# Resampling products in 32-by-64 and 64-by-32 tiles of the TensorE array, with filters without zero blocks

**Profiler page.** The page is one execution under the profiler, slowest core; times in us unless marked ns, Lnnn a source line. Parts: engine busy times, 40 slices in busy tenths (PEclk is TensorE's granted clock), DMA queues, the critical chain, the costliest instruction groups (busy, mean ns, idle before and its releaser), DMA issues.

```text
span 637.8 us, 7735 instructions; the slowest of 8 cores (621.0 to 637.8 us)
## 1 busy us (share of the span) xinstructions
PE 537.8 (84%) x3024; PEld 258.1 (40%) x3024; DVE 442.2 (69%) x661; ACT 213.7 (34%) x371; POOL 243.0 (38%) x117
## 2 busy tenths in 40 slices
PE   3996977999888997959996967798689989884995
PEld 1554453455333453324452423453334323362441
DVE  0567659657778598785987588878726869773575
ACT  1220100345433443634421344344455531123031
POOL 5000200178484277592374227536645840000000
PEclk9997765688676887988997987899679999978899
DMA  8200350170000440000620000000000000000001
GB/s 249 90 2 4 77 122 0 27 172 2 1 1 2 98 101 1 2 1 2 136 62 0 2 0 1 1 1 1 0 3 0 0 2 21 13 33 0 1 0 67
DMA packets 10069, 20.61 MB, mean 32 GB/s; under 512 B 2288, under 2 KB 3184, under 8 KB 10032
## 3 DMA queue, kind: packets, MB, share of 16 engines
q1 hardware_dynamic: 9024, 18.06, 11.1%
q10 hardware_dynamic: 720, 1.26, 0.9%
q0 software_dynamic: 288, 0.79, 0.6%
HBM read 5.36 MB, written 2.10 MB: 12 GB/s over the span
## 4 chain that ended last, share of the span: by engine, by line
PE 54%; DVE 27%; issue 11%; DMA 3%; ACT 3%; ACTq 0%; POOL 0%; POOLq 0%; DVEq 0%
PE ps L1061 17%; PE ps L1088 9%; PE ps L1128 8%; PE ps L1109 7%; DVE mxh L712 7%; DVE total L735 4%; PE ps L1328 3%; DVE att L737 3%; PE ps L1139 2%; DVE st L592 2%; PE ps L1318 2%; DMA ident<-in_ident 1%; PE ps L1222 1%; DMA ks<-lo 1%; DVE k L835 1%
## 5 line engine op out<-in xcount | busy, mean ns | idle before, releaser
L517 POOL TENSOR_TENSOR acc<-acc,prob 128x1024 f32<-128x1024 f32 x80 | 189.5, 2389 | 69.3 <-ACT prob L960 69.2
L960 ACT ACTIVATE prob<-ps 128x512 f32<-128x512 f32 x256 | 141.5, 595 | 202.5 <-PE ps L1088 202.2
L712 DVE TENSOR_REDUCE mxh<-ps 128x1 f32<-128x512 f32 x256 | 161.5, 681 | 37.5 <-PE ps L1109 37.0
L1109 PE MATMUL ps<-ks,qs 96*128 96x512 f32 x256 | 121.2, 496 | 39.4 <-DVE mxh L712 35.3
L1088 PE MATMUL ps<-qs,ks 97*128 97x512 f32 x256 | 131.7, 526 | 8.5 <-ACT prob L960 8.2
L513 POOL TENSOR_TENSOR acc<-prob 128x1024 f32<-128x1024 f32 x16 | 37.9, 2374 | 138.0 <-ACT prob L960 137.9
L1088 PEld LDWEIGHTS ps<-qs,ks 97*128 97x128 f32 x256 | 54.4, 215 | 84.8 <-ACT prob L960 50.0
L1109 PEld LDWEIGHTS ps<-ks,qs 96*128 96x128 f32 x256 | 59.3, 233 | 68.3 <-DVE mxh L712 53.1
L1128 PE MATMUL ps<-prob,vo 128*32 128x512 f32 x512 | 81.8, 717 | 0.9 <-ACT prob L960 0.9
L526 POOL TENSOR_TENSOR rstd<-gve,minus_half 128x2 f32<-128x2 f32 x6 | 4.2, 699 | 122.5 <-DVE gve L619 122.5
L1061 PE MATMUL ps<-xn,wqk 128*128 128x512 f32 x64 | 37.4, 727 | 2.1 <-DVE xn L637 1.1
(11 more groups left out here) (142 smaller groups left out, 566.0 us busy)
## 6 DMA issues: line engine op xcount, KB each, us to landing
qs<-hi SPq DMA_DIRECT2D x28, 128.0 KB, 2.4
ks<-hi SPq DMA_DIRECT2D x28, 128.0 KB, 2.4
stream<-in_x SPq DMA_DIRECT2D x4, 512.0 KB, 9.8
out<-xn SPq DMA_DIRECT2D x4, 512.0 KB, 2.9
qs<-lo SPq DMA_DIRECT2D x14, 128.0 KB, 2.4
ks<-lo SPq DMA_DIRECT2D x14, 128.0 KB, 2.4
wqk<-in_wqk SPq DMA_DIRECT2D x1, 512.0 KB, 8.5
wkv<-in_wkv SPq DMA_DIRECT2D x1, 512.0 KB, 10.3
```

What stands on the lines that cost most here:

```text
L517: pool.tensor_tensor(acc[:, heads, :], acc[:, heads, :], prob[:, now, heads, :], ALU.add)\
L712: dve.tensor_reduce(mxh[:, k, e:e + 1], ps[:, max_bank(b, at), :], AX_X, ALU.max, negate=True).then_inc(max_ok.sem, 1)
L960: act.activation(prob[:, at % PROBS, h, :], ps[:, k % 2, :], ACT.Exp).then_inc(p_ok.sem, 1)
L1109: pe.matmul(ps[:, max_bank(b, k), :], qs[0:STACK, u, head, (s // 2) * P:(s // 2 + 1) * P], ks[0:STACK, (u // 2) * Q4 + head, e * HALF:(e + ...
```

**Timings so far.**

| | before |
|---|---|
| median time (lowest to highest) | 652.86 us (645.03 to 655.12) |
| span of the profiled execution, slowest of 8 cores | 637.8 us |
| PE busy (matmul) | 537.8 us, 84% |
| VectorE (DVE) busy | 442.2 us, 69% |
| ScalarE (ACT) busy | 213.7 us, 34% |
| GpSimd (POOL) busy | 243.0 us, 38% |
| granted TensorE clock, mean of the eight cores | 0.857 to 0.893 |

**Task.**

```python
# x: (16, 256, 32, 32) float32; four blocks, each fed by the one before
x = _L0_conv_ref(x, ...)   # attention between rows of each channel's 32x32 plane, 1x1 convolutions
x = _L1_conv_ref(x, ...)   # group norm, 8-head attention over 1024 positions, projection, residual
x = _L2_conv_ref(x, ...)   # group norm, linear attention, group norm, gelu, 1x1 convolution
x = _L3_conv_ref(x, ...)   # bias, resampling up, leaky relu, resampling down

def _fir1d(x, k, up, down, pad0, pad1, axis):   # 12 taps along one axis: zero-stuff, pad, correlate, subsample
    ...

# in _L3_conv_ref
out = input + bias[None, :, None, None]
upf = up_filter * UP
out = _sep_upfirdn(out, upf, UP, 1, UP_PAD)                  # 32x32 -> 64x64
out = jax.nn.leaky_relu(out, NEG_SLOPE) * FLRELU_SCALE
out = _sep_upfirdn(out, down_filter, 1, DOWN, DOWN_PAD)      # 64x64 -> 32x32
```

**Patch.** The filters are held once for each group of 32 (up) or 64 (down) partitions, without zeros. `wide` and `tall` take tiles of 32 rows (contraction) by 64 columns (outputs), four in an event; `short` and `narrow` take tiles of 64 rows by 32 columns, eight in an event. Tiles that share columns of the array write different banks. The halves of the middle tensors are laid out anew to suit; the number of events, their banks and the other engines' operations stay, except that the preparation has one multiplication less.

```diff
@@ -184,9 +184,8 @@
         avg16 = sb("avg16", [P, P])
 
 
-        up_w = sb("up_w", [P, 2, P])
-        up_m = sb("up_m", [P, 2, P])
-        dn_m = sb("dn_m", [P, 2, W])
+        up = sb("up", [P, UPH])
+        dn = sb("dn", [P, W])
         ones = sb("ones", [P, DH])
         inv0 = sb("inv0", [P, CT])
         add0 = sb("add0", [P, CT])
@@ -379,8 +378,8 @@
         early = [(wq0, weights["wq0"]), (vec, vectors), (ident, consts["ident"])]
         loads = [(wr0, weights["wr0"]), (avg8, consts["avg8"]), (wqk1, weights["wqk1"]), (rowc, rows),
                  (wv1, weights["wv1"]), (wp1, weights["wp1"]), (wkv2, weights["wkv2"]), (wo2, weights["wo2"]),
-                 (avg16, consts["avg16"]), (up_w, filters["up_w"]), (up_m, filters["up_m"]), (dn_m, filters["dn_m"])]
-        PREP_V = 7
+                 (avg16, consts["avg16"]), (up, filters["up"]), (dn, filters["dn"])]
+        PREP_V = 6
         PREP_P = 5
         MAX_BANKS = (2, 3, 5)
         UNIT0_BANKS = (2, 3, 5, 0, 1, 4)
@@ -554,9 +553,8 @@
                     ins.then_inc(prep_v.sem, 1)
 
 
-                prepared(dve.tensor_scalar(up_w[:, :, :], up_w[:, :, :], 2.0, None, ALU.mult))
-                prepared(dve.tensor_scalar(up_m[:, :, :], up_m[:, :, :], 2.0, None, ALU.mult))
-                prepared(dve.tensor_scalar(dn_m[:, :, :], dn_m[:, :, :], ROOT2 ** 0.5, None, ALU.mult))
+                prepared(dve.tensor_scalar(up[:, :], up[:, :], 2.0, None, ALU.mult))
+                prepared(dve.tensor_scalar(dn[:, :], dn[:, :], ROOT2 ** 0.5, None, ALU.mult))
                 dve.tensor_tensor(b_z[:, :], vv("b_out"), vv("b_fir"), ALU.add)
 
                 dve.tensor_scalar(wqk1[:, :, :], wqk1[:, :, :], float(DH) ** -0.25, None, ALU.mult)
@@ -1310,32 +1308,37 @@
                 half(hf, [wo2[:, kt, ct * P:(ct + 1) * P] for kt in range(CT)], channel_tiles(o2[i]), bank)\
                     .then_inc(z_mm.sem, 1)
 
-            def wide(i, ct, half, bank):
-
+            def wide(i, ct, m, bank):
+
+                if m == 0:
+                    pe.wait_ge(t1_ok.sem, t1_ok(i, ct + 1))
+                for cb in (2 * m, 2 * m + 1):
+                    at = slice(32 * cb, 32 * cb + 32)
+                    for half in range(2):
+                        ins = pe.matmul(ps[UPH * half:UPH * half + UPH, bank + cb % 2, :], up[at, :],
+                                        t1[i][at, ct, half * HALF:(half + 1) * HALF], start=True, stop=True)
+                ins.then_inc(wu_mm.sem, 1)
+
+            def tall(i, ct, q, bank):
+
+                m, half = q // 2, q % 2
                 if half == 0:
-                    pe.wait_ge(t1_ok.sem, t1_ok(i, ct + 1))
-                for p in range(2):
-                    ins = pe.matmul(ps[:, bank + p, :], up_w[:, p, :], t1[i][:, ct, half * HALF:(half + 1) * HALF],
-                                    start=True, stop=True)
-                ins.then_inc(wu_mm.sem, 1)
-
-            def tall(i, ct, q, bank):
-
-                p, half = q // 2, q % 2
-                if p == 0:
-                    pe.wait_ge(u1_ok.sem, u1_ok(i, 2 * ct + half + 1))
-                for a in range(2):
-                    ins = pe.matmul(ps[:, bank + a, :], up_m[:, a, :], u1[i][:, half, p * HALF:(p + 1) * HALF],
-                                    start=True, stop=True)
+                    pe.wait_ge(u1_ok.sem, u1_ok(i, 2 * ct + m + 1))
+                for j in range(2):
+                    at = slice(UPH * half + 32 * j, UPH * half + 32 * j + 32)
+                    for x in range(2):
+                        ins = pe.matmul(ps[UPH * x:UPH * x + UPH, bank + j, :], up[at, :],
+                                        u1[i][at, m, x * HALF:(x + 1) * HALF], start=True, stop=True)
                 ins.then_inc(hu_mm.sem, 1)
 
-            def short(i, ct, p, bank):
-
-                pe.wait_ge(u2_ok.sem, u2_ok(i, 4 * ct + 2 * p + 2))
-                for j in range(4):
-                    for g in range(2):
-                        ins = pe.matmul(ps[32 * j:32 * j + 32, bank + g, :], dn_m[:, g, :],
-                                        u2[i][:, p, j // 2, j % 2, :], start=True, stop=True)
+            def short(i, ct, m, bank):
+
+                pe.wait_ge(u2_ok.sem, u2_ok(i, 4 * ct + 2 * m + 2))
+                for half, j in ((0, 0), (0, 1), (1, 0), (1, 1)):
+                    to = slice(UPH * half + 32 * j, UPH * half + 32 * j + 32)
+                    for x in range(2):
+                        at = slice(UPH * x, UPH * x + UPH)
+                        ins = pe.matmul(ps[to, bank + x, :], dn[at, :], u2[i][at, m, half, j, :], start=True, stop=True)
                 ins.then_inc(hd_mm.sem, 1)
 
             def narrow(i, ct, bank):
@@ -1343,8 +1346,9 @@
                 pe.wait_ge(d1_ok.sem, d1_ok(i, 4 * ct + 4))
                 for cb in range(4):
                     for half in range(2):
-                        ins = pe.matmul(ps[32 * cb:32 * cb + 32, bank + half, :], dn_m[:, half, :],
-                                        d1[i][:, cb // 2, (cb % 2) * HALF:(cb % 2 + 1) * HALF], start=True, stop=True)
+                        at = slice(UPH * half, UPH * half + UPH)
+                        ins = pe.matmul(ps[32 * cb:32 * cb + 32, bank + half, :], dn[at, :],
+                                        d1[i][at, cb // 2, (cb % 2) * HALF:(cb % 2 + 1) * HALF], start=True, stop=True)
                 ins.then_inc(wd_mm.sem, 1)
 
             def side(event):
@@ -1428,13 +1432,6 @@
         a = np.asarray(a)
         return np.ascontiguousarray(a.reshape(-1, P, a.shape[-1]).transpose(1, 0, 2))
 
-    def by_half(a):
-
-        halves = np.zeros((P, 2, a.shape[-1]), np.float32)
-        for p in range(2):
-            halves[64 * p:64 * p + 64, p] = a[64 * p:64 * p + 64]
-        return halves
-
     def toeplitz(taps, index):
 
         padded = np.concatenate([np.asarray(taps)[::-1], np.zeros(1, np.float32)])
@@ -1465,13 +1462,9 @@
     arrays["rows"] = np.ascontiguousarray(np.broadcast_to(row, (P, row.size)))
 
     wide = toeplitz(a[L3 + "up_filter"], 2 * np.arange(W)[:, None] - np.arange(UPH)[None] + 6)
-    up = np.zeros((2, 2, W, 2, 2, W), np.float32)
-    for g in range(2):
-        up[:, g, :, g] = wide.reshape(W, 2, W)
-    arrays["up_m"] = by_half(up.reshape(P, P))
-    arrays["up_w"] = by_half(up.transpose(0, 1, 2, 4, 3, 5).reshape(P, P))
+    arrays["up"] = np.tile(wide, (4, 1))
     narrow = toeplitz(a[L3 + "down_filter"], np.arange(UPH)[:, None] - 2 * np.arange(W)[None] + 5)
-    arrays["dn_m"] = by_half(np.tile(narrow, (2, 1)))
+    arrays["dn"] = np.tile(narrow, (2, 1))
 
     arrays["ident"] = np.eye(P, dtype=np.float32)
 

```

More of the change, by code:

```diff
@@ L1311, in z_product @@
                     .then_inc(z_mm.sem, 1)
-            def wide(i, ct, half, bank):
-                if half == 0:
+            def wide(i, ct, m, bank):
+                if m == 0:
                     pe.wait_ge(t1_ok.sem, t1_ok(i, ct + 1))
-                for p in range(2):
-                    ins = pe.matmul(ps[:, bank + p, :], up_w[:, p, :], t1[i][:, ct, half * HALF:(half + 1) * HALF],
-                                    start=True, stop=True)
+                for cb in (2 * m, 2 * m + 1):
[3 more added lines that the diff above has]
+                                        t1[i][at, ct, half * HALF:(half + 1) * HALF], start=True, stop=True)
@@ new lines, in tall @@
+                if half == 0:
+                    pe.wait_ge(u1_ok.sem, u1_ok(i, 2 * ct + m + 1))
[4 more added lines that the diff above has]
+                                        u1[i][at, m, x * HALF:(x + 1) * HALF], start=True, stop=True)
+                ins.then_inc(hu_mm.sem, 1)
+            def short(i, ct, m, bank):
[5 more added lines that the diff above has]
+                        ins = pe.matmul(ps[to, bank + x, :], dn[at, :], u2[i][at, m, half, j, :], start=True, stop=True)
```

**Outcome.** Faster: a run takes 3.1% less time than it did.

| | before | after |
|---|---|---|
| median time (lowest to highest) | 653.38 us (645.03 to 655.12) | 629.92 us (629.04 to 639.5) |
| ratio, 95% interval | | 0.9693 (0.9595 to 0.9792) |
| span of the profiled execution, slowest core | 637.8 us | 627.2 us |
| PE busy | 537.8 us | 505.1 us |
| VectorE busy | 442.2 us | 444.0 us |

A forecast was written before the change was run, and what follows sets the result against it. The prediction took PE to bound both resampling stretches, with VectorE limiting the gain at the end. About 7 us there and 5 us for image 0 summed to 12 us, to 641 us; predicted 642 us, range 632 to 654.

The forecast's parts named there:

- all four kinds of product would halve: Resampling products of both images: 68.2 us of PE halves if tiles of different rows overlap, 34 us off PE.
- the tiles would take turns: Resampling products: tiles in different rows writing the same columns run one after another, every line keeps its time, 656 us.
- the tail would gain about 7 us of 17: Image 1's resampling at the program's end: about 7 us earlier instead of 17, since VectorE's transposes and leaky operations stay.
- image 0 would gain 5 us among the attention steps: Image 0's resampling among image 1's last attention steps: first two products save 4.3 us, 5 us taken in all.
- a lower clock in the tail would cancel the gain there: Tail, where PE would idle more: granted clock falls from 0.93; at half clock the tail gains nothing.
- The sum, 12 us to 641 or 642 us: Whole kernel: the gains of the end and of image 0 together, 12 us, to 641 us; predicted 642 us.
- The likelier forecast, within 2%: Whole kernel: time within 2% of the kernel before, chance 0.60, against 0.36 for faster by over 2%.

The follow-up runs named there:

- second comparison: The changed kernel, unedited, run again beside the kernel before on the same chip: 632.55 us against 650.0 us.

**Why the prediction was right and where it was wrong.**

**Main cause.** The kernel became 3% faster (629.9 against 653.4 us, ratio 0.9693). What every core gains comes from the last image's resampling, alone at the end of the program, which no longer waits for PE. From the last image's first z product (the 1x1 convolution right ahead of the resampling) to the end a core took 48.1 to 48.5 us before and 40 us after. Before, the chain of waits there ran through PE without a break; after, it ran through VectorE. When the same tiled products were issued twice, so that PE was busy for 34 us of this tail, it took 42 us. With the up products issued four times and the down products twice, and PE busy for 48.0 us, it took 54.6; the kernel before, with PE busy for 41.9 us, took 48.4. The gain is PE's time, down to a floor of 40 us that VectorE sets. It makes 8 of the 23.5 us between the medians. The rest came with pairs of cores at a lowered clock and is in part open, as the last paragraph of this section tells.

**That all four kinds of product would halve: right for the down products, too little for the up products.** At full clock 16 records of a down product took 1.09 us instead of 1.94. Tiles of 32 rows by 64 columns ran at once not only within an event but across two events that use different rows: two events of the first up product took 1.11 us instead of 3.44. The prediction counted four such tiles at a time; the records show eight. All four kinds together took 39.6 us instead of 68.2, part of it at a lower clock, a saving of 28.6 where 34 was forecast. That the tiles would take turns, its strongest way to the other side, did not happen. The Trainium skill, "TensorEngine Tiling (Array Packing)", Key Properties, says that different tiles can execute loads and matmuls in parallel; the trace agrees, with 1.11 us.

**That the tail would gain about 7 us of 17, VectorE setting the rest: right.** Measured 8.3 us (48.3 to 40.0). Issued twice, the products kept PE busy 6.5 us longer in the tail and lengthened it by only 2, so VectorE was already the floor.

**That image 0 would gain 5 us among the attention steps: wrong.** It gained nothing: 55.6 us from its first resampling product to the last image's kv products (the first ones of the linear attention) before, 55.7 to 57.3 after. PE did save its time, and with it both VectorE's leaky operations and GpSimd's additions of the exponentials came to run without pauses, side by side. The four leaky operations took 12.0 us instead of 7.2, and an addition of GpSimd 3.0 instead of 2.34. The prediction had no term for two engines that slow each other. When GpSimd's additions there were cut to 8 columns, the leaky operations took under 5 us, and the stretch 54.7 us in the kernel before and 48.1 in the changed one: 6.6 us that the change earns when GpSimd is out of the way and loses when it is not. About 1.5 us of the loss went by the clock: with the additions in place PE paused for 5.9 us, and its next product of four records took 3.4 us instead of 1.96. The Trainium skill, "GPSIMD Engine Reference", Key points, says that GpSimd shares its SBUF interfaces with VectorE and contends with instructions of two SBUF inputs; the leaky operation is one, and the trace agrees.

**That a lower clock in the tail would cancel the gain there: it fell, and cost little.** The mean granted clock of the tail went from 0.92 to 0.80 on six cores, where PE had begun to idle between the products, and to 0.68 on the other two. The tail took 39.9 to 40.2 us at 0.80, and 41.1 and 42.4 us at 0.68, so the lower clock cost 1 to 2.4 us of a gain of 8. Between the two images' resampling it cost more. From image 0's first resampling product to image 1's first z product it took 105.6 to 105.9 us before and 107.0 to 112.8 after, so image 0's half ended at a loss of 1 to 7 us.

**The sum, 12 us to 641 or 642 us: too little, and made of parts that did not come.** The median of 629.9 us lies 2 us below the predicted range of 632 to 654; the ratio applied to the 652.86 us known beforehand gives 632.8, just inside it. The likelier forecast, within 2%, missed. On a core that nothing disturbs the change gave less than the sum: the fastest core of each execution went from 620.7 to 613.7 us, 7 us, the 8.3 of the tail less 1.5 that image 0's half lost. That the time fell in or near the range is therefore luck in part. On the slowest core, which is the time, it gave more: 17.4 us in the second comparison (648.2 to 630.8 us). The prediction had no term for this. Neighbouring pairs of cores get a lowered clock for part of an execution, and in 21 of 22 executions of the kernel before the slowest core had one. In the kernel before such a pair, when it was hit in the tail, took 56.5 us for it instead of 48.3, at a mean clock of 0.76. After the change the two cores at 0.68 took 41.1 and 42.4. So a lowered core gains 14 us or more in the tail where another gains 8. By this estimate, from two executions, 7 and 6 make 13 of the 17 us. The rest stays open. In the 22 executions 43 of 88 pairs ended beyond 635 us and 21 beyond 645; in 10 of the changed kernel 4 of 40 and none. Part of this is the 7 us by which all cores moved. Whether PE's smaller load also makes such drops rarer or shorter was not isolated, and no profile shows an execution in which a pair of the kernel before ended at 650 us.

**What to carry to other kernels.**

Small contractions can be laid on separate rows of the array with no zeros. Here two consecutive events on different rows overlapped too (1.11 us instead of 3.44), so count the tiles in flight over the whole sequence and not in one event. Ask of the next engine, before counting the gain, what floor it sets and what it will run beside: here VectorE, released sooner, ran beside GpSimd and took 12.0 us for what had taken 7.2. Where the time is that of the slowest of many cores, taking work off PE in a stretch that PE bounds also takes away most of what a lowered clock adds there: 8 us before, 1 to 2.4 after.

**What the runs showed of the hardware.**

**Contention of VectorE and GpSimd.** A leaky operation of 128 by 1024 elements, both inputs in SBUF, took 1.22 us with GpSimd idle and 3.0 us beside a gapless row of GpSimd additions, which themselves went from 2.34 to 3.0 us. The multiplication of the attention output by the reciprocals of its sums, also with both inputs in SBUF, took 1.45 to 2.1 us beside the additions and 0.29 with them cut to 8 columns.

**Lowered clock in pairs of cores, across dies.** In the first profile of the kernel before, from 120 to 160 us, core 0 and then core 2:

```profile
120.00:160.00 40.00, 40.00 (x180) 20.41 (x183) 27.04 (x44) 18.92 (x34) 28.14 (x12) 0.81 0.36 80
...
120.00:160.00 40.00, 39.88 (x205) 19.43 (x204) 29.62 (x49) 21.50 (x39) 28.59 (x13) 1.00 0.36 80
```

Cores 1, 4 and 5 had 0.81 as well, and cores 3, 6 and 7 had 1.00, so cores of both dies had it and on neither die all four. The four ended 8 us or more behind the others (636.7 to 637.8 us against 621.0 to 628.4), with tails as long as theirs. 0.81 lies between the two levels of 1.2 and 2.4 GHz. The Trainium skill, "TensorE: Matmul & The Clock Gate", Seeing it yourself, tells of a limiter that takes a whole die to 13/16 of the clock; the level agrees with the 0.81 of the trace, but here it held pairs of cores and not a die, and the measurement decides.
